# Layer 2 with samples on the partitions, a sixth field picked by products, and a reordered start in a recommender tower

### What is the reference?

```python
e = stack([tbl_f[ids[:, f]] for f in range(26)], axis=1)       # 1024 x 26 x 32
x1 = einsum('bik,bjk,hij->bhk', e, e, W1) + b1[None, :, None]  # 128 channels
x2 = einsum('bik,bjk,hij->bhk', x1, e, W2) + b2[None, :, None]
z = sum(concatenate([x1, x2], axis=1), axis=-1)                # 1024 x 256
h = concatenate([z, dense_ctx], axis=1)                        # 1024 x 272
h = maximum(h @ W_top1 + b_top1, 0.0)                          # 512
h = maximum(h @ W_top2 + b_top2, 0.0)                          # 256
y = h @ W_top3                                                 # 1024 x 1
```

### Which lines change?

Layer 2's product is turned round: the activations of layer 1 are the stationary side, the weights the moving side, so the 128 samples lie on the partitions and the 256 outputs along the row. Its bias, the bend at zero and layer 3 (a weighted sum along the row) become two operations on VectorE; before, they were two operations on ScalarE, a product on TensorE and a copy on ScalarE. Field 19, with 1250 rows, is picked by products as well, into a bank of the ring; the three parts of the tables are now read as upper half-words of 32-bit words, with two subtractions in place of five operations. W2's load is issued right behind W1's. For the first tile the diagonals of its first half are written ahead of those of the second, and the moments of that half wait for these alone. The spreading of the later tiles' ids and W_top2's load are issued later, and the counts of the warm-up products are 8, 2, 2 and 10 where they were 8, 4 and 12.

```diff
-    RUNS = [(17, 2, 1), (21, 3, 2)]
+    RUNS = [(17, 2, 1), (21, 3, 2), (19, 1, 1)]
-    NX, CH, PARTS = len(PICKED), 8, 3
+    NX, CH, MORE, PARTS = len(PICKED), 8, 2, 3
+    CHUNKS = [CH] * (NX - 1) + [CH + MORE]
...
+        def upper_part(j):
+            return view(upper, j * N_CHUNKS * K * 2 + BIG, [2, N_CHUNKS * K])
...
-        WARM_UP = (8, 4, 12)
+        WARM_UP = (8, 2, 2, 10)
+        N_HOT = CH + MORE
...
             sp.dma_start(ids_all[:], ids.rearrange("(t p) f -> p t f", p=P)).then_inc(ids_in, 16)
-            sp.dma_start(w_dense, w_top1[2 * P:2 * P + DC, :]).then_inc(w_dense_in, 16)
             sp.dma_start(w1_raw, w1.rearrange("h i j -> h (i j)")).then_inc(w1_in, 16)
+            sp.dma_start(w2_raw, w2.rearrange("h i l -> h (i l)")).then_inc(w2_in, 16)
             sp.dma_start(bias_in[:, 0:1], b1.rearrange("(h a) -> h a", a=1)).then_inc(b_in, 16)
             sp.dma_start(bias_in[:, 1:2], b2.rearrange("(h a) -> h a", a=1)).then_inc(b_in, 16)
-            sp.dma_start(w2_raw, w2.rearrange("h i l -> h (i l)")).then_inc(w2_in, 16)
+            sp.dma_start(w_dense, w_top1[2 * P:2 * P + DC, :]).then_inc(w_dense_in, 16)
...
-            sp.wait_ge(drained, F_M0)
-            for k in range(2, TILES):
-                spread_ids(sp, k, ids_rest[:, (k - 2) * NX * P:(k - 1) * NX * P])
...
+                if k == 0:
+                    sp.wait_ge(w_parts, 2)
+                    sp.dma_start(wt2[:], w_top2.rearrange("(c p) n -> p c n", p=P)).then_inc(wt2_in, 16)
+                if k + 2 < TILES:
+                    spread_ids(sp, k + 2, ids_rest[:, k * NX * P:(k + 1) * NX * P])
                 if k:
                     store(k - 1)
...
+                for j in range(PARTS - 1):
+                    if j:
+                        dve.wait_ge(split, j)
+                    nc.vector.tensor_tensor(parts[:, j + 1, :], parts[:, j, :], upper_part(j),
+                                            ALU.subtract).then_inc(split, 1)
...
-                for c in range(CH):
-                    nc.vector.tensor_scalar(dst[:, c * NX * P:(c + 1) * NX * P], src[:, j * NX * P:(j + 1) * NX * P],
+                for c in range(CH + MORE):
+                    x, n = (0, NX) if c < CH else (NX - 1, 1)
+                    at = hot_at(x, c)
+                    nc.vector.tensor_scalar(dst[:, at:at + n * P], src[:, (j * NX + x) * P:(j * NX + x + n) * P],
                                             row_f[:, c:c + 1], None, ALU.is_equal).then_inc(hot_ready, 1)
...
+            def output(k):
+                h2 = h2_bank[:, 0:N2]
+                dve.wait_ge(h2_full, k + 1)
+                if k == 0:
+                    dve.wait_ge(mlp_in, 16 * 4)
+                nc.vector.tensor_tensor(h2, h2, bias2[:], ALU.add).then_inc(h2_biased, 1)
+                dve.wait_ge(h2_biased, k + 1)
+                nc.vector.scalar_tensor_tensor(h2, h2, 0.0, wt3[:], ALU.max, ALU.mult,
+                                               accum_out=y_sb[:, k:k + 1]).then_inc(y_ready, 1)
...
                 products_au(k, 0)
+                if k >= 2:
+                    output(k - 2)
...
-                    for c in range(CH):
-                        mm = nc.tensor.matmul(hot_p[:, x * PARTS * K:(x + 1) * PARTS * K],
-                                              hot[:, (c * NX + x) * P:(c * NX + x + 1) * P], parts[:, x * CH + c, :],
-                                              start=(c == 0), stop=(c == CH - 1))
-                mm.then_inc(hot_full, 1)
+                    dst = ring_bank(pick_fill(k))[:, 0:PARTS * K] if x == NX - 1 else \
+                        hot_p[:, x * PARTS * K:(x + 1) * PARTS * K]
+                    for c in range(CHUNKS[x]):
+                        at = hot_at(x, c)
+                        mm = nc.tensor.matmul(dst, hot[:, at:at + P],
+                                              view(upper, chunk_at(x, c) * K * 2 + BIG, [N_CHUNKS * K * 2, PARTS], [2, K]),
+                                              start=(c == 0), stop=(c == CHUNKS[x] - 1))
+                    if x == NX - 2:
+                        mm.then_inc(hot_full, 1)
+                mm.then_inc(ring_full, 1)
...
-                if h == 0:
-                    pe.wait_ge(diag_ready, k * DIAG + DIAG)
+                pe.wait_ge(diag_ready, 2 * Q if k == 0 and h == 0 else k * DIAG + DIAG)
...
             def layer2(k):
-                for m in range(C2):
-                    for c in range(C1):
-                        if m == 0:
-                            pe.wait_ge(drained, layer1_fill(k) + c + 1)
-                        mm = nc.tensor.matmul(h2_bank[:, m * P:(m + 1) * P], wt2[:, c, m * P:(m + 1) * P],
-                                              h1_sb[:, c, :], start=(c == 0), stop=(c == C1 - 1))
+                if k == 0:
+                    pe.wait_ge(wt2_in, 16)
+                if k:
+                    pe.wait_ge(y_ready, k)
+                for c in range(C1):
+                    pe.wait_ge(drained, layer1_fill(k) + c + 1)
+                    mm = nc.tensor.matmul(h2_bank[:, 0:N2], h1_sb[:, c, :], wt2[:, c, :],
+                                          start=(c == 0), stop=(c == C1 - 1))
                 mm.then_inc(h2_full, 1)
-            def layer3(k):
-                pe.wait_ge(h2_ready, k * C2 + C2)
-                for c in range(C2):
-                    mm = nc.tensor.matmul(h2_bank[0:1, C2 * P:(C2 + 1) * P], wt3[:, c:c + 1], h2_sb[:, c, :],
-                                          start=(c == 0), stop=(c == C2 - 1))
-                mm.then_inc(y_full, 1)
...
-            pe.wait_ge(init_ready, N_INIT + 1)
-            pe.wait_ge(mlp_in, 16 * 5)
+            warm_up(WARM_UP[3], ring_bank(F_T1)[:, 0:P])
+            pe.wait_ge(init_ready, 2 * N_INIT)
+            pe.wait_ge(mlp_in, 16 * 4)
...
             act.wait_ge(init_ready, N_INIT)
-            for i in range(4):
-                h, first = divmod(i * 2, Q)
-                diagonals_au(0, h, range(first, first + 2))
-                drain_weights(F_M0 - 4 + i)
+            diagonals_au(0, 0)
+            drain_weights(F_M0 - 4)
             diagonals_t(0)
-
-            act.wait_ge(w_repeated, 1)
-            nc.scalar.activation(w_words[0], h2_bank[0:DR, 0:N1], ACT.Copy).then_inc(w_copied, 1)
+            for n in range(F_M0 - 3, F_M0):
+                drain_weights(n)
+            diagonals_au(0, 1)
             moments(0, 0)
             moments(0, 1)
+            last_pick(1)
             act.wait_ge(w_left, 3)
...
-                layer2(k - 1)
+                if k + 1 < TILES:
+                    last_pick(k + 1)
```

More of the change, by code:

```diff
@@ L32, in build_tower, with hot_at, chunk_at @@
     assert NF == 2 * GA + GT and K == 32 and H == P
-    RUNS = [(17, 2, 1), (21, 3, 2)]
+    RUNS = [(17, 2, 1), (21, 3, 2), (19, 1, 1)]
     PICKED = [f + step * i for f, n, step in RUNS for i in range(n)]
-    NX, CH, PARTS = len(PICKED), 8, 3
+    NX, CH, MORE, PARTS = len(PICKED), 8, 2, 3
+    CHUNKS = [CH] * (NX - 1) + [CH + MORE]
     XP = tables[PICKED[0]].shape[0] // CH
-    assert all(tables[f].shape[0] == XP * CH for f in PICKED) and XP <= P
+    assert all(tables[f].shape[0] == XP * n for f, n in zip(PICKED, CHUNKS)) and XP <= P
+    N_CHUNKS = sum(CHUNKS)
+    HOTS = N_CHUNKS * P
+    def hot_at(x, c):
+        return (c * NX + x if c < CH else CH * NX + c - CH) * P
+    def chunk_at(x, c):
+        return x * CH + c
     GATHERED_T = [f for f in range(T0, NF) if f not in PICKED]
@@ L96, in build_tower @@
         ms = early[:, (L1 + NC2) * P:(L1 + NC2 + GT) * P]
-        hot_at = (L1 + NC2 + GT) * P
-        hot_rest = early[0:XP, hot_at:hot_at + NX * CH * P // 2].bitcast(BF16)
-        assert hot_at + NX * CH * P // 2 >= NF * NF + 2 * NF * H
         pairs = sb("pairs", [P, UNITS, UB, RS])
         odd = pairs[:, UNITS // 2:].rearrange("p u b r -> p (u b r)")
[L104 to L111, removed]
+        ids_first = odd[0:XP, 0:2 * NX * P]
+        hot_first = odd[0:XP, 2 * NX * P:2 * NX * P + HOTS // 2].bitcast(BF16)
+        parts = sb("parts", [XP, PARTS, N_CHUNKS * K])
+        row_i = sb("row_i", [XP, CH + MORE], I32)
+        row_f = sb("row_f", [XP, CH + MORE])
         ids_f = sb("ids_f", [P, NX, TILES])
@@ L117, in build_tower @@
         ids_rest = cin[0:XP, 0:(TILES - 2) * NX * P]
-        w1_sym = sb("w1_sym", [P, RW])[:]
-        gw_rows = sb("gw_rows", [P, G0 + G1])[:]
+        hot_rest = cin[0:XP, (TILES - 2) * NX * P:(TILES - 2) * NX * P + HOTS // 2].bitcast(BF16)
+        w1_at = UNITS // 2 * UB * RS - RW - G0 - G1
+        w1_sym, gw_rows = odd[:, w1_at:w1_at + RW], odd[:, w1_at + RW:w1_at + RW + G0 + G1]
         cubic_w = sb("cubic_w", [P, NV, H])
+        w2_raw = cubic_w[:].rearrange("p v h -> p (v h)")[:, 0:NF * H]
         gram_w = sb("gram_w", [P, 3, H])
@@ L126, in build_tower @@
         wt2 = sb("wt2", [P, C1, N2])
-        wt3 = sb("wt3", [P, C2])
+        wt3 = sb("wt3", [P, N2])
         dense_rows = sb("dense_rows", [P, TILES, DC])
```

(107 more changed lines are left out.)

38 lines of the change are left out of this document (18 added, 20 removed).

### What does the profiler show before the change?

The page is one execution under the profiler, slowest core; times in us unless marked ns, Lnnn a source line. Parts: engine busy times, 40 slices in busy tenths (PEclk is TensorE's granted clock), DMA queues, the critical chain, the costliest instruction groups (busy, mean ns, idle before and its releaser), DMA issues.

```text
span 263.3 us, 6193 instructions
## 1 busy us (share of the span) xinstructions
PE 253.7 (96%) x2542; PEld 247.5 (94%) x2542; DVE 190.8 (72%) x380; ACT 175.8 (67%) x403; POOL 168.8 (64%) x175
## 2 busy tenths in 40 slices
PE   7999997799989999999999999999999999999996
PEld 7889996799979999999999999999999999999995
DVE  5968999935996889399939993979589938970000
ACT  4767349547967795779567956795678567866513
POOL 4778877777777777777777777777777777000000
PEclk9999999569999999999999999999999999999999
DMA  7880011556410110111011111111011111000000
GB/s 159 248 219 17 10 12 17 71 111 102 76 28 12 27 29 15 15 26 30 13 15 25 28 14 15 25 29 17 10 31 25 15 12 27 17 0 2 13 12 3
DMA packets 17403, 10.35 MB, mean 39 GB/s; under 512 B 6665, under 2 KB 16848, under 8 KB 17248
## 3 DMA queue, kind: packets, MB, share of 16 engines
q1 hardware_dynamic: 10960, 7.14, 10.3%
q0 software_dynamic: 5376, 2.76, 9.8%
q10 hardware_dynamic: 1040, 0.07, 0.3%
HBM read 9.28 MB, written 0.68 MB: 38 GB/s over the span
## 4 chain that ended last, share of the span: by engine, by line
PE 92%; DMA 3%; issue 2%; ACT 2%; POOL 0%; SPq 0%; POOLq 0%
PE ring L686 38%; PE z_bank L720 19%; PE h_bank L747 6%; PE hot_p L671 5%; PE ring L656 3%; PE ring L737 3%; PE z_bank L604 3%; PE ring L712 3%; PE ring L739 3%; DMA gram_rows<-early 2%; PE ring L700 2%; PE h_bank L754 2%; PE ring L734 1%; ACT early L787 1%; PE ring L623 1%
## 5 line engine op out<-in xcount | busy, mean ns | idle before, releaser
L331 POOL DMA_INDIRECT rows_e<-in_tbl_dram,ids_all x168 | 168.0, 1000 | 53.5 <-issue 50.6
L686 PEld LDWEIGHTS ring<-block_e,pairs 128*80 128x80 f32 (+1 forms) x1024 | 100.2, 178 | 5.3 <-issue 5.3
L686 PE MATMUL ring<-block_e,pairs 128*80 128x44 f32 (+1 forms) x1024 | 101.1, 267 | 3.8 <-issue 3.8
L526 DVE TENSOR_TENSOR pairs<-emb_p,emb_t 128x512 f32<-128x512 f32 (+1 forms) x48 | 63.1, 1343 | 0.3
L720 PE MATMUL z_bank<-early,cubic_w 128*128 128x128 f32 x496 | 57.2, 276 | 0.0
L720 PEld LDWEIGHTS z_bank<-early,cubic_w 128*128 128x128 f32 x496 | 56.0, 192 | 0.0
L837 ACT ACTIVATE early<-ring 128x432 f32<-128x432 f32 x64 | 33.9, 530 | 19.3 <-PE ring L686 18.3
L820 ACT ACTIVATE block_e<-emb_t 32x256 f32<-32x256 f32 x64 | 42.0, 656 | 1.4
L517 DVE STREAM_TRANSPOSE emb_t<-rows_e 128x256 f32<-128x256 f32 (+3 forms) x48 | 15.6, 349 | 34.5 <-DMA rows_e<-in_tbl_dram,ids_all 33.7
L843 ACT ACTIVATE early<-ring 64x160 f32<-64x160 f32 x64 | 19.0, 296 | 20.2 <-PE ring L686 19.8
L526 DVE TENSOR_TENSOR pairs<-hot_p,emb_t 128x800 f32<-128x800 f32 (+1 forms) x32 | 27.8, 916 | 0.3
(11 more groups left out here) (103 smaller groups left out, 259.8 us busy)
## 6 DMA issues: line engine op xcount, KB each, us to landing
rows_e<-in_tbl_dram,ids_all POOLq DMA_INDIRECT x168, 2.5
cin<-gram_rows SPq DMA_DIRECT2D x6, 312.5 KB
early<-in_L_rec_W_dram SPq DMA_DIRECT2D x1, 1664.0 KB, 9.9
wt<-in_W_top_dram SPq DMA_DIRECT2D x2, 512.0 KB, 6.6
gram_rows<-early SPq DMA_DIRECT2D x8, 80.0 KB
pairs<-in_tbl_dram SPq DMA_DIRECT2D x5, 125.0 KB
gram<-gram_rows SPq DMA_DIRECT2D x8, 56.0 KB
early<-in_L_rec_W_dram SPq DMA_DIRECT2D x1, 338.0 KB, 3.5
```

Source lines behind the costliest of these rows:

```text
L331: nc.gpsimd.indirect_dma_start(out=rows_e[:, k % 2, f * K:(f + 1) * K], out_offset=None, in_=tables[f], in_offset=bass.IndirectOffsetOnAxi ...
L526: nc.vector.tensor_tensor(dst, in0, in1, ALU.mult).then_inc(pairs_ready, 1)
L686: mm = nc.tensor.matmul(bank[0:rows, to:to + Q * cols], pairs[:, u, b, r0:r0 + rows], view(block_flat[u], b * Q * QS + f0, [QS, Q], [1, co ...
```

### How fast was the old version?

| what | value |
|---|---|
| median of 3 runs | 264.59 us |
| the profiled execution: its own time, its span | 265.06 us, 263.3 us |
| granted clock, mean of the span | 0.981 |
| TensorE (PE) busy | 253.7 us, 96% |
| VectorE (DVE) busy | 190.8 us, 72% |
| ScalarE (ACT) busy | 175.8 us, 67% |
| GpSimd (POOL) busy | 168.8 us, 64% |
| moments on TensorE (L686), 1024 records | 101.1 us busy |
| gathers on GpSimd (L331), 168 | 168.0 us busy, 53.5 us idle before them, most of it issue |
| share of TensorE in the chain that ended last | 92% |

### What did the forecast say?

The prediction took TensorE to bound the kernel: 264.6 - 4.7 (second tile) - 0.6 (end) = 259.3 us, or 263.5 with the clock down. Predicted 259.5 us, range 256.3 to 263.8.

### Did it help?

New time over old: 1.0079, so slower.

The change made the kernel slower, by 0.8%. Over 17 runs each the median went from 264.52 to 266.66 us; the ratio is 1.0079 with a 95% interval of 1.0058 to 1.0099. The forecast was 259.5 us. The profiled execution of the changed kernel took 267.98 us, with a span of 266.2 us. It is the longest of the 17, which lie between 264.5 and 268.0 us, so its single times are not quite those of a middling execution.

The account below looks back on a forecast made before the run.

Parts of the forecast that it names:

- two VectorE operations replace two ScalarE ones and a product: At the kernel's end, VectorE operations take over from ScalarE's and layer 3's product goes, saving 0.60 us.
- W2 behind W1 and fewer warm-up products should bring the whole chain another 2 us forward.: At the start, the earlier W2 load and fewer warm-up products bring the whole chain another 2 us forward.
- The gap before the first moments closes, and the clock with it comes back.: First tile: the 3.79 us wait for ScalarE's diagonals closes; some 4 us of the moments' 16.48 us return.
- About 4.7 us stay at the second tile, since its gathered rows come late.: Second tile: late gathered rows limit the lead kept to about 4.7 us, against moments starting at 75.01 before.
- 8 to 10: After the first tile's moments: TensorE would be 8 to 10 us ahead of the kernel before.
- the forecast's bound of 70.3 us: Second tile: its first half's products end at about 70.3 us instead of 71.65, with one gather fewer, 1.3 us.
- A 35% chance that the clock falls again there.: Second tile: TensorE waits some 4 us after ten warm-up products; a falling clock gives back 4 to 5 us; 35%.
- The later tiles about cancel.: Each later tile: ten added picks cost 0.47 us, layer 3 leaving TensorE saves 0.60 us; about no change.
- The way to slower that was named: Picks reading every second half-word run at half speed, 8 x 2.35 us more, giving about 278 us; slower overall 0.08.

### Why was the prediction wrong?

**The main cause: the last store.** The forecast said that at the end two VectorE operations replace two ScalarE ones and a product, about 0.6 us less, and stopped at the last arithmetic. That part held: from the start of the last layer-2 product to the result it is 2.88 us (255.47 to 258.35) where it was 3.62 (258.10 to 261.72). But turning layer 2 round put the 128 outputs of a tile on 128 partitions, and the store became 128 runs of 4 bytes. The wait for the last one is 7.0 us where it was 0.8; so the last result came 3.37 us earlier than before (258.35 against 261.72), and the span ended 2.9 us later (266.2 against 263.3). Storing four runs of 128 bytes instead, all else as changed, took 262.38 us (ratio to before 0.9866, against 1.0079), and the kernel before with only such a column store took 272.76 us (1.0299). The forecast had no term for the store, though the line with the new store is in the diff.

**"W2 behind W1 and fewer warm-up products should bring the whole chain another 2 us forward."** This had the wrong sign: the CIN products started at 22.70 us, 3.90 later than before. The loads of the biases and of the dense weights, which the diff moved behind W2's 1664 KB, came late: VectorE waited 2.5 us for the biases, and TensorE's product with the dense weights, which the diff also moved ahead of other work on TensorE, waited for its load by 1.0 to 3.3 us in those runs that came to it early. With only the loads put back into their order the kernel took 264.45 us (0.9965), some 3.0 us less. In the profiled execution TensorE also ran the products that spread the ids in 5.48 us, 0.23 us for each of 24 records, where 20 took 2.44 before, 0.12 each; in five variants the same 24 took 2.9 to 3.1 us, so this belongs to that execution and not to the change alone.

The fewer warm-up products by themselves brought no gain. With the loads in their old order the CIN products began at 19.31 us with the new counts and at 19.01 with the old ones. The new counts left out 2.2 us of products there (0.61 us where it was 2.84), but TensorE's granted clock was 0.53 and 0.62 from 10 to 14 us, where it was 1.00 with the old counts, and 16 records of products there took 3.42 us in place of 1.94. These are two single traces. With the counts alone put back into the changed kernel the time, 267.74 us (265.69 to 269.65), shows no gain either.

**The gap before the first moments closes, and the clock with it comes back.** Right. The gap of 3.79 us is gone, and the moments of the first tile run from 48.33 to 60.51 us, 12.2 us, with a granted clock of 1.00 where 10 us of them had 0.63.

**About 4.7 us stay at the second tile, since its gathered rows come late.** The size was off, and the reason: 2.43 us stayed, and not the gathers set it. TensorE was only 3.71 us ahead when the first tile's moments were done, where the forecast had 8 to 10, and its own work, the ten warm-up products of 2.2 us among it, kept it busy up to 72.58 us. VectorE worked almost without a pause through the 50s and began the tile's transposes at 61.51, with 0.2 us of wait for gathered rows in the whole kernel. With store, loads and first counts undone together VectorE began them at 57.87, without a wait, and the moments began at 68.88, 6.1 us earlier than before the change. So the forecast's bound of 70.3 us, which took 1.3 us for one gather off the arrival of the rows at 61.84, was not one: the rows were there 4 us earlier. VectorE's row in that run:

```profile
57.87 0.77 DVE L570 STREAM_TRANSPOSE emb_t<-rows_e 128x256 f32<-128x256 f32 x2
```

The forecast overlooked that the diff also issues the spreading of the later tiles' ids later. Before, its six transfers of 312.5 KB were issued from 45.9 to 64.0 us, while the second tile's rows were gathered; now they come behind the first tile's moments, one a tile. From 50 to 60 us the DMA engines' mean busy share fell from 0.59 to 0.07, and the gathers of the second tile's rows, as far as the trace has their landing, took 2.3 us in the median where they took 3.9 (issued from 46 to 62 us). That the one caused the other no run shows by itself.

**A 35% chance that the clock falls again there.** It didn't, but the wait of some 4 us on which this hung never came: TensorE, late from the start, went from the warm-up products into the moments. Without the ten products it waited 1.55 us, and the clock stayed at 1.00.

**The later tiles about cancel.** Right: 26.07 us a tile before and after. The ten additional picks cost 0.47 us (all picks of a tile took 60.51 to 62.69, 2.18 us, where it was 64.22 to 65.93, 1.71), layer 3's product is gone.

**The way to slower that was named**, picks at half speed from every second half-word, did not happen: 40 picks took 1.90 us after 1.88. The range ended at 263.8 and missed the time because its slow side held only the clock, not the store and not a later start. The 259.77 us that the kernel took with store, loads and counts undone is close to the forecast of 259.5, but in part by luck: more was won at the second tile than the forecast had, for a reason that it didn't have.

### What carries over to other kernels?

Follow the last value of a kernel out to memory: turning a product so that its result lies one value a partition turns the store into as many short runs, and at the end nothing hides it. A transpose of 0.2 us ahead of the store was worth 5.6 us here. When a large load is moved forward, look at the small loads that it passes and at who waits for them first. A bound read from a wait of before holds only while what went on around that wait stays as it was: rows that the forecast had at 60.5 us were there at 57.9.

### What did the runs show of the hardware that was not expected?

The last store of 512 bytes made the issuing engine wait 0.8 us when it was one run of 512 bytes, 1.0 us as four runs of 128 bytes, and 7.0 to 7.6 us as 128 runs of 4 bytes. The number of runs alone doesn't make it: the changed kernel has another store, of 160 runs of 512 bytes to a buffer in DRAM, and the longest wait for it was 2.0 us. Nor do the DMA engines move data for so long. Behind the last store's issue their mean busy share is 0.08 between 259 and 260 us, and 0.00 from there to the end of the span. What passes in these last 6 us isn't shown, and no other short lengths were tried.

These rows show it. First the wait for the other store (us in total, times, longest), then stretches of the changed kernel (bounds, length; busy us of TensorE, its weight loads, VectorE, ScalarE and GpSimd; granted clock; DMA share, GB/s):

```profile
SPq L336 <- DMA gram_rows<-early: 14.8, 8, 2.0
```

```profile
259.00:260.00 1.00, 0.00 (x0) 0.00 (x0) 0.00 (x0) 0.00 (x0) 0.00 (x0) 1.00 0.08 1
...
261.00:262.00 1.00, 0.00 (x0) 0.00 (x0) 0.00 (x0) 0.00 (x0) 0.00 (x0) 0.50 0.00 0
```

The granted clock's column does not show every slow stretch. In the changed kernel it reads 1.00 from the start, while the ids' products took 0.23 us a record, twice the usual. With the store of four runs of 128 bytes the same column shows the fall, TensorE having waited 3.27 us just before (0.50 is 1.2 GHz, 1.00 is 2.4; stretches of that run, columns as above):

```profile
10.00:12.00 2.00, 0.00 (x1) 0.00 (x1) 0.12 (x2) 0.00 (x0) 1.39 (x3) 1.00 0.40 115
12.00:14.00 2.00, 2.00 (x3) 0.42 (x4) 2.00 (x21) 0.05 (x1) 1.70 (x2) 0.53 0.41 130
14.00:16.00 2.00, 2.00 (x11) 1.77 (x11) 2.00 (x9) 1.33 (x3) 1.39 (x3) 0.50 0.67 161
```

The Trainium skill, "TensorE: Matmul & The Clock Gate", section "What's actually happening", says that the array is at half rate by default and that activity releases it, and that the moment varies from run to run. The traces agree in that the pace varies from run to run: the same 24 records took 5.48 us in the changed kernel's run and 2.88 to 3.06 in those of its five variants. That the 5.48 us are the half rate is read from the pace alone. Both kinds of start end alike: the CIN products began at 22.70 us after the slow one, which reached the dense weights when they had landed, and at 22.92 with the store of four runs, which was at full pace, waited for them, and then ran at half.
